# A recommendation tower on one core: TensorE's order after the look-ups rewritten, the last round of gathers taken gather by gather

## What was changed

TensorE's loop with the look-ahead of two rounds is replaced by an order written out. The seven early rounds are multiplied first; from then on each round is transposed and multiplied in turn, with the `back` and the layers of the tile before between the rounds. Tile 2's `back`, `layer1` and `layer2` all stand ahead of round 14's products. Eight transposes of the identity (`keep_warm`) follow; then each gather of the last round has a semaphore of its own, is transposed into a bank of its own as it lands, is copied by ScalarE (gathers 0 and 2) or VectorE (1 and 3), and its 16 products follow. All other rounds are copied by ScalarE alone. The orders of ScalarE and VectorE follow TensorE's, and the wait for tile 2's second layer and that layer itself are gone from the last tile's code.

```diff
--- before.py
+++ after.py
@@ -41,9 +41,9 @@
 
 TURN_AFTER = {2: 0, 3: 1, 4: 2, 6: 3, 7: 4, 8: 5, 9: 6}
 EARLY = len(TURN_AFTER)
-AHEAD = 2
 W1_AFTER = 4
 WARM = 16
+WAIT_WARM = 8
 
 
 def tower(nc, ids, hot_ids, dense, hot_tables, table_rows, w1, b1, w2, b2, w3, out):
@@ -118,7 +118,10 @@
         rows_in = [sem(f"rows_in{r}") for r in range(ROUNDS)]
         weights_in, biases_in = sem("weights_in"), sem("biases_in")
         blocks_up = sem("blocks_up")
-        dve_blocks, act_blocks = sem("dve_blocks"), sem("act_blocks")
+        act_blocks = sem("act_blocks")
+        last_rows_in = [sem(f"last_rows_in{n}") for n in range(BLOCK)]
+        last_blocks_up = sem("last_blocks_up")
+        dve_last_blocks, act_last_blocks = sem("dve_last_blocks"), sem("act_last_blocks")
         grams_up = sem("grams_up")
         turned_ready, packed = sem("turned_ready"), sem("packed")
         back_up, pairs_ready = sem("back_up"), sem("pairs_ready")
@@ -132,20 +135,18 @@
 
         LAST = TILES - 1
 
-        def on_act(r):
-
-            return r < EARLY or r % 2 == 1
-
-        def act_done(r):
-            return sum(on_act(q) for q in range(r + 1))
-
-        def dve_done(r):
-            return r + 1 - act_done(r)
-
         def block(r):
             t, q = divmod(r, TILE_ROUNDS)
             dst = feats_t[:, t, ROUND * q:ROUND * (q + 1), :, 0:COLD].rearrange("d j s f -> d (j s) f")
             return dst, block_ps[r % 2][:, :].rearrange("d (b f) -> d b f", f=COLD)
+
+
+        last_block_ps = [block_ps[0], block_ps[1], gram_ps[TILES % 2][:, 0, :], gram_ps[TILES % 2][:, 1, :]]
+
+        def last_block(n):
+            j = ROUND * (TILE_ROUNDS - 1) + (ROUND // BLOCK) * n
+            dst = feats_t[:, TILES - 1, j:j + ROUND // BLOCK, :, 0:COLD].rearrange("d j s f -> d (j s) f")
+            return dst, last_block_ps[n][:, 0:P].rearrange("d (b f) -> d b f", f=COLD)
 
         def grams(t, first, last):
             whole = gram_ps[t % 2][:, :, 0:HALF_SUB * FEATS].rearrange("p h (j g) -> p g h j", g=FEATS)
@@ -202,7 +203,7 @@
                 nc.gpsimd.indirect_dma_start(
                     emb[:, k, :], None, table_rows,
                     bass.IndirectOffsetOnAxis(ap=rows_at[:, k:k + 1], axis=0),
-                ).then_inc(rows_in[k // BLOCK], 16)
+                ).then_inc(rows_in[k // BLOCK] if k < GATHERS - BLOCK else last_rows_in[k % BLOCK], 16)
 
         @engines.vector
         def _(dve):
@@ -243,10 +244,6 @@
                 low_part(j)
                 onehots(j, range(HALF, DVE_LOOKS))
 
-            def empty_block(r):
-                dve.wait_ge(blocks_up, r + 1)
-                nc.vector.tensor_copy(*block(r)).then_inc(dve_blocks, 1)
-
             def turn(t):
                 dve.wait_ge(grams_up, TILE_ROUNDS * (t + 1))
                 if t > 0:
@@ -265,20 +262,17 @@
                                                accum_out=y_all[:, t:t + 1]).then_inc(y_ready, 1)
 
             dve.wait_ge(biases_in, 16 * 3)
-            for r in range(ROUNDS):
-                t, q = divmod(r, TILE_ROUNDS)
-                ahead = r + AHEAD
-                if EARLY <= ahead < ROUNDS and not on_act(ahead):
-                    empty_block(ahead)
-                if q == TILE_ROUNDS - 1:
-                    turn(t)
-                if q == TILE_ROUNDS - 1 and 0 < t < LAST:
-                    layer3(t - 1)
+            for t in range(LAST):
+                turn(t)
+                layer3(t)
+            for n in range(1, BLOCK, 2):
+                dve.wait_ge(last_blocks_up, n + 1)
+                nc.vector.tensor_copy(*last_block(n)).then_inc(dve_last_blocks, 1)
+            turn(LAST)
             dve.wait_ge(turned_ready, 2 * TILES)
             nc.vector.tensor_copy(*pairs_of(1, 2)).then_inc(last_packed[1], 1)
             dve.wait_ge(last_back_up, 2)
             nc.vector.tensor_copy(pairs_t[0:CHUNK, 1, :], last_back_ps[1]).then_inc(last_pairs_ready[1], 1)
-            layer3(LAST - 1)
             layer3(LAST)
 
         @engines.scalar
@@ -355,17 +349,23 @@
                                          ).then_inc(h1_ready, 1)
 
             act.wait_ge(biases_in, 16 * 3)
-            for r in range(ROUNDS):
-                t, q = divmod(r, TILE_ROUNDS)
-                ahead = r + AHEAD
-                if EARLY <= ahead < ROUNDS and on_act(ahead):
-                    empty_block(ahead)
-                if q == 0 and t > 0:
-                    pack(t - 1)
-                if q == 1 and t > 0:
-                    back(t - 1)
-                if q == 2 and t > 0:
-                    layer1(t - 1)
+            pack(0)
+            back(0)
+            empty_block(EARLY)
+            layer1(0)
+            for t in range(1, LAST):
+                r = TILE_ROUNDS * (t + 1)
+                pack(t)
+                empty_block(r)
+                empty_block(r + 1)
+                back(t)
+                layer1(t)
+                empty_block(r + 2)
+                if t < LAST - 1:
+                    empty_block(r + 3)
+            for n in range(0, BLOCK, 2):
+                act.wait_ge(last_blocks_up, n + 1)
+                nc.scalar.copy(*last_block(n)).then_inc(act_last_blocks, 1)
 
             act.wait_ge(turned_ready, 2 * LAST + 1)
             act.wait_ge(back_up, LAST)
@@ -375,7 +375,6 @@
             for c in (0, 2):
                 act.wait_ge(last_back_up, c + 1)
                 nc.scalar.copy(pairs_t[0:CHUNK, c, :], last_back_ps[c]).then_inc(last_pairs_ready[c], 1)
-            act.wait_ge(h2_up, LAST)
             for n in range(N1):
                 act.wait_ge(last_h1_up, n + 1)
                 nc.scalar.activation(h1[:, n, :], last_h1_ps[n], ACT.Relu,
@@ -419,30 +418,31 @@
             def turn_block(r):
                 pe.wait_ge(rows_in[r], 16 * BLOCK)
                 if r >= 2:
-                    if on_act(r - 2):
-                        pe.wait_ge(act_blocks, act_done(r - 2))
-                    else:
-                        pe.wait_ge(dve_blocks, dve_done(r - 2))
+                    pe.wait_ge(act_blocks, r - 1)
                 for n in range(BLOCK):
                     last = nc.tensor.transpose(block_ps[r % 2][:, P * n:P * (n + 1)], emb[:, BLOCK * r + n, :],
                                                ident[:, :])
                 last.then_inc(blocks_up, 1)
 
+            def products(t, js):
+                for j in js:
+                    half, i = divmod(j, HALF_SUB)
+                    for s in range(GROUP):
+                        one = feats_t[:, t, j, s, :]
+                        last = nc.tensor.matmul(gram_ps[t % 2][SUB * s:SUB * s + FEATS, half, FEATS * i:FEATS * (i + 1)],
+                                                one, one, start=True, stop=True)
+                return last
+
             def gram_round(r):
                 t, q = divmod(r, TILE_ROUNDS)
-                if on_act(r):
-                    pe.wait_ge(act_blocks, act_done(r))
-                else:
-                    pe.wait_ge(dve_blocks, dve_done(r))
+                pe.wait_ge(act_blocks, r + 1)
                 if q == 0 and t >= 2:
                     pe.wait_ge(turned_ready, 2 * (t - 1))
-                for k in range(ROUND):
-                    half, i = divmod(ROUND * q + k, HALF_SUB)
-                    for s in range(GROUP):
-                        one = feats_t[:, t, ROUND * q + k, s, :]
-                        last = nc.tensor.matmul(gram_ps[t % 2][SUB * s:SUB * s + FEATS, half, FEATS * i:FEATS * (i + 1)],
-                                                one, one, start=True, stop=True)
-                last.then_inc(grams_up, 1)
+                products(t, range(ROUND * q, ROUND * (q + 1))).then_inc(grams_up, 1)
+
+            def keep_warm(times):
+                for k in range(times):
+                    nc.tensor.transpose(back_ps[:, k % BLOCK, :], ident[:, :], ident[:, :])
 
             def back(t):
                 pe.wait_ge(packed, t + 1)
@@ -475,8 +475,7 @@
                 up.then_inc(h2_up, 1)
 
             pe.wait_ge(ident_set, 1)
-            for k in range(WARM):
-                nc.tensor.transpose(back_ps[:, k % BLOCK, :], ident[:, :], ident[:, :])
+            keep_warm(WARM)
             for j in range(HOT):
                 look_up(j)
                 if j in TURN_AFTER:
@@ -486,23 +485,48 @@
             pe.wait_ge(dense_placed, 1)
             pe.wait_ge(gram_blank, 1)
             pe.wait_ge(weights_in, 16 * (K1 + 1))
-            for r in range(ROUNDS):
-                t, q = divmod(r, TILE_ROUNDS)
-                if EARLY <= r + AHEAD < ROUNDS:
-                    turn_block(r + AHEAD)
+            for r in range(EARLY):
                 gram_round(r)
-                if q == 1 and t > 0:
-                    back(t - 1)
-                if q == 2 and t > 0:
-                    layer1(t - 1)
-                if q == 3 and t > 0 and t < LAST:
-                    layer2(t - 1)
+            back(0)
+            layer1(0)
```

(35 more changed lines are left out.)

## The program it belongs to

```python
e = jnp.stack([tbl_0[ids[:, 0]], ..., tbl_25[ids[:, 25]]], axis=1)      # 512 x 26 x 128
combined = jnp.concatenate([e, r_dense_x[:, None, :]], axis=1)          # 512 x 27 x 128
interact = jnp.einsum('bfd,bgd->bfg', combined, combined)
z = interact[:, _TRIU_I, _TRIU_J]                                       # 512 x 351
h = jnp.concatenate([z, r_dense_x], axis=1)                             # 512 x 479
h = jnp.maximum(h @ W_top1 + b_top1, 0.0)                               # 512 x 512
h = jnp.maximum(h @ W_top2 + b_top2, 0.0)                               # 512 x 256
y = h @ W_top3                                                          # 512 x 1
```

## Baseline

| what | value |
|---|---|
| time, median of 3 runs | 117.86 us (117.46 to 118.77) |
| the profiled execution | 117.69 us, its span 115.9 us |
| PE busy (TensorE matmul) | 93.6 us, 81% |
| POOL busy (GpSimd) | 69.8 us, 60% |
| DVE busy (VectorE) | 54.4 us, 47% |
| ACT busy (ScalarE) | 51.9 us, 45% |
| chain that ended last, by engine | POOL 58%, issue 17%, PE 13%, DMA 6%, DVE 3% |

### Profiler output for the unedited kernel

One profiled execution on the slowest core, in us unless ns is written; L12 is line 12 of the kernel. 1 busy time (PEld: TensorE's weight loads), 2 busy tenths in 40 slices (PEclk: granted clock), 3 DMA queues, 4 the chain that ended last, 5 costly groups with the idle time before them and its releaser, 6 DMA issues.

```text
span 115.9 us, 3290 instructions
## 1 busy us (share of the span) xinstructions
PE 93.6 (81%) x1436; PEld 77.2 (67%) x1436; DVE 54.4 (47%) x114; ACT 51.9 (45%) x81; POOL 69.8 (60%) x70
## 2 busy tenths in 40 slices
PE   4769979999999997976559999372999709996990
PEld 4658756887868874755448997251998407984980
DVE  3299949989999989500140206300203700025202
ACT  4083897789987988741023043030023202134130
POOL 2177878787777877777677677677777730000000
PEclk9999999999999999999955899999589995999999
DMA  2899674998999683122122212112112110000000
GB/s 65 244 362 337 208 221 164 240 341 273 218 326 354 238 320 118 48 59 59 51 58 61 51 45 72 47 51 68 50 47 66 51 47 6 0 6 0 0 0 1
DMA packets 6670, 14.40 MB, mean 124 GB/s; under 512 B 1920, under 2 KB 2176, under 8 KB 6656
## 3 DMA queue, kind: packets, MB, share of 16 engines
q1 hardware_dynamic: 4464, 9.74, 25.9%
q0 software_dynamic: 2048, 4.20, 13.3%
q10 hardware_dynamic: 144, 0.26, 1.1%
HBM read 14.19 MB, written 0.00 MB: 122 GB/s over the span
## 4 chain that ended last, share of the span: by engine, by line
POOL 58%; issue 17%; PE 13%; DMA 6%; DVE 3%; POOLq 1%; DVEq 0%
POOL emb L202 58%; DMA ids_sb<-ids 4%; PE gram_ps L519 2%; DMA emb<-table_rows,rows_at 2%; PE gram_ps L443 2%; PE mlp_ps L474 2%; PE mlp_ps L525 2%; PE back_ps L464 1%; PE mlp_ps L464 1%; POOLq L53 1%; PE block_ps L427 1%; PE back_ps L452 1%; DVE turned L254 1%; PE mlp_ps L461 1%; DVE turned L256 0%
## 5 line engine op out<-in xcount | busy, mean ns | idle before, releaser
L202 POOL DMA_INDIRECT emb<-table_rows,rows_at x64 | 69.2, 1081 | 23.2 <-issue 19.2
L223 DVE TENSOR_SCALAR onehot<-hot_ids_all,row_of 128x512 fp32r<-128x512 int32 x70 | 28.8, 480 | 0.2 <-DMA hot_ids_all<-hot_ids 0.2
L399 PE MATMUL gram_ps<-onehot,table_hi 128*128 128x512 f32 x80 | 23.4, 414 | 2.1 <-ACT table_hi L320 1.5
L409 PE MATMUL gram_ps<-onehot,table_lo 128*128 128x512 f32 x80 | 22.5, 404 | 0.3
L254 DVE STREAM_TRANSPOSE turned<-gram_ps 128x672 f32<-128x672 f32 x4 | 3.5, 884 | 33.8 <-PE gram_ps L443 33.8
L427 PE MATMUL block_ps<-ident,emb 128*128 128x128 f32 x64 | 11.3, 305 | 9.6 <-DMA emb<-table_rows,rows_at 9.6
L399 PEld LDWEIGHTS gram_ps<-onehot,table_hi 128*128 128x128 f32 x80 | 14.9, 195 | 6.2 <-ACT table_hi L320 1.9
L409 PEld LDWEIGHTS gram_ps<-onehot,table_lo 128*128 128x128 f32 x80 | 15.2, 195 | 4.7 <-DVE table_lo L231 1.6
L443 PE MATMUL gram_ps<-feats_t 128*27 128x27 f32 x1024 | 14.4, 202 | 4.8 <-issue 3.8
L443 PEld LDWEIGHTS gram_ps<-feats_t 128*27 128x27 f32 x1024 | 11.9, 113 | 8.5 <-issue 6.4
L427 PEld LDWEIGHTS block_ps<-ident,emb 128*128 128x128 f32 x64 | 8.4, 156 | 11.8 <-DMA emb<-table_rows,rows_at 10.8
(11 more groups left out here) (50 smaller groups left out, 74.1 us busy)
## 6 DMA issues: line engine op xcount, KB each, us to landing
table<-tbl SPq DMA_DIRECT2D x9, 512.0 KB, 4.0
hot_ids_all<-hot_ids SPq DMA_DIRECT2D x9, 256.0 KB, 5.5
emb<-table_rows,rows_at POOLq DMA_INDIRECT x64, 3.8
w_sb<-w SPq DMA_DIRECT2D x4, 256.0 KB, 5.3
table<-tbl SPq DMA_DIRECT2D x2, 256.0 KB, 4.9
w_sb<-w SPq DMA_DIRECT2D x1, 512.0 KB, 4.9
hot_ids_all<-hot_ids ACTq DMA_DIRECT2D x1, 256.0 KB, 4.5
dense_sb<-dense SPq DMA_DIRECT2D x1, 256.0 KB, 6.5
```

Source lines behind the costliest of these rows:

```text
L202: nc.gpsimd.indirect_dma_start(emb[:, k, :], None, table_rows, bass.IndirectOffsetOnAxis(ap=rows_at[:, k:k + 1], axis=0),).then_inc(rows_i ...
L223: nc.vector.tensor_scalar(onehot[v][:, c, :], hot_ids_all[:, j, :], row_of[:, c:c + 1], None, ALU.is_equal).then_inc(dve_onehots, 1)
L399: nc.tensor.matmul(look_ps[v], table_hi[v][:, c, :], onehot[v][:, c, :], start=(c == 0), stop=False)
L409: last = nc.tensor.matmul(look_ps[v], table_lo[v][:, c, :], onehot[v][:, c, :], start=False, stop=(c == LOOKS - 1))
```

## Timing with the edit

Slower: a run takes 1.8% more time than it did.

The kernel after takes 119.3 us in the median of 20 runs, the kernel before 117.88 us in as many beside it; the ratio is 1.018, with a 95% interval of 1.012 to 1.024. The forecast was 110.0. The profiled execution after took 118.05 us, its span is 116.2.

The account below looks back on a forecast made before the run. The prediction took TensorE's order to set the end, with the last gathers landing unchanged at 95.4 us. Tile 3's turn 5.9 us earlier plus 1.97 off the tail gave 117.86 - 7.9 = 110.0 us, range 108.4 to 112.2.

Parts of the forecast that it names:

- From block 13 to the end of round 14's products: TensorE's work ahead of the last round, tile 2's layers included: forecast from 85.4 to 95.5 us, 10.1 us.
- The eight warming transposes: Added on TensorE between round 14's products and the last round: forecast to take 1.0 us, to 96.5.
- From the last round's transposes to tile 3's turn: Transposes, last copy and last quarter of products: forecast 1.3 us, the turn beginning near 97.8, 5.9 us earlier than 103.67.
- Taking tile 2's second layer out of the tail: In the chain ahead of tile 3's first layer: moving that layer earlier was to save 1.97 us.
- TensorE's start on block 13: Ahead of the end: forecast near 85.4 us, when round 13's gathers land, after a wait of TensorE.
- The way to slower that was named: Waits between rounds leave the clock at 0.50 through tile 2's layers and tail: adds some 11 us, near 121; slower 0.03.

## Afterwards

### Why the prediction was wrong

The prediction said 110.0 us, 7.9 us faster; measured are 119.3 us, 1.8% slower (1.2 to 2.4). Almost all of its terms held, and one failed: the time at which TensorE begins the last stretch.

**What held.** From block 13 to the end of round 14's products the forecast gave 10.1 us (85.4 to 95.5); it took 9.5 (94.13 to 103.59). The eight warming transposes were put at 1.0 us on the path and took 1.03. From the last round's transposes to tile 3's turn 1.3 us were forecast; by the chain it took 1.26 (104.62 to 105.88). Taking tile 2's second layer out of the tail was to give 1.97 us; from the turn to the end of the span it went from 12.2 to 10.3 us.

**What failed.** The forecast set TensorE's start on block 13 by the landing of the gathers, 85.4 us, "after a wait of TensorE". In the kernel after it came there at 94.13, 8.7 us later; counted from the first product of pairs, where the look-ups end, it came after 43.6 us instead of 33.2. Between 50 and 106 us it waited for no gather, where it had waited 8.6 us for gathers before. The last blocks had landed at 93.8 and were taken up at about 104.4. A new order at the end can give back only what the work ahead of it leaves; I costed what follows 85.4 and took for granted that the work from the first product to there, which the same diff rewrites, would still keep up with the gathers. It did not.

**The main cause: TensorE fell behind in the rewritten part ahead of the end, at two places, each worth some 6 us by itself.**

- *ScalarE's order.* The packing of a tile's pairs, which must wait for VectorE's turn, was put ahead of the copy of the next tile's first block, and all blocks after round 6 now go through ScalarE, where VectorE had copied rounds 8, 10, 12 and 14, the first blocks of both tiles among them. So TensorE stood 2.7 us ahead of round 8's products and 2.7 us ahead of round 12's; in the timeline of the kernel after (L335 is the packing, L311 the copy) the packing ends at 77.66, the copy at 78.16, the products start at 78.21. With the copy put ahead of the packing, and nothing else, the kernel took 113.4 us instead of 119.3.

```profile
76.87 0.79 ACT L335 COPY pairs<-turned 128x351 f32<-128x351 f32 x1 [4.15 <-DVE turned L253]
...
77.56 0.60 ACT L311 COPY feats_t<-block_ps 128x512 f32<-128x512 f32 x1
...
78.21 0.98 PE L432 MATMUL gram_ps<-feats_t 128*27 128x27 f32 x64 [2.71 <-ACT feats_t L311]
```

- *The front.* The seven early rounds in a row stopped three times, 5.5 us in all, against 3.8 us in two stops before. The granted clock fell to 0.50 and stayed there 13.6 us instead of 6.8, and tile 0's first layer took 6.3 us instead of 3.7. A wait of 1.2 us for that layer's results came on top, since ScalarE copied block 7 ahead of them. No block had been transposed ahead: round 8's products ended 28.7 us after the first product, where the kernel before had them at 21.2 with two more blocks turned. With the front alone back in its earlier order the kernel took 113.3 us; in its profile the stops are 3.1 us, the first layer takes 3.7, and the wait for its results is gone.

With both undone, and the new end kept, it took 111.4 us (0.949 of the kernel before, 0.918 to 0.979). The two costs overlap, since 5.9 and 6.0 us alone make 8 together: in the earlier order of the front round 8's block is copied in time, but TensorE then stands 2.4 us for the packing itself, so only round 12's wait is left for the exchange to take. By the medians the two places thus account for 7.9 of the 9.3 us between forecast and result. What the new end gives when TensorE comes to it in time no run shows: with both undone TensorE came to block 13 36.5 us after the first product, where the forecast needed 33.2, and in that profiled execution, whose look-ups ended late, it took the last gather up some 6.7 us after its landing.

**The way to slower that was named.** The prediction put it in the clock alone, through tile 2's layers and the whole tail, at 121 us. The clock was indeed low, but in the front (56.1 to 69.7 us) and around block 13 (94 to 97), and at 1.00 from 98 us on. With plain products put among the seven rounds the clock stayed at 1.00 in the front, and the time did not fall (120.1 us, 0.995 to 1.031 of the kernel before): the added products took 6.3 us themselves, and the stops shrank by only 4.5. In its profile the seven rounds, tile 0's layers and round 7 were still done 2.1 us sooner, which puts the gain of the full clock there near 3.9 us, an estimate that the time does not bear out. How much of the front's 6 us is clock, how much stops and how much the lost look-ahead is therefore not settled.

**What could have been read.** In the kernel before, the chain of waits runs along GpSimd up to the last landing because TensorE had caught up with the gathers: it was busy without a gap from 59.4 to 73.4 us, and first stood waiting for one until 75.4. Its spare time from there to the last landing was three waits of 2.1, 3.0 and 3.4 us, and only the first two lie ahead of 85.4. The new order wants more done by then: at 85.4 the kernel before was still in tile 1's first layer, with round 11 (87.63), tile 1's second layer and round 12 (91.09) to come, all of which now stand ahead of block 13.

```profile
75.42 0.66 PE L427 MATMUL block_ps<-ident,emb 128*128 128x128 f32 x4 [2.07 <-DMA emb<-table_rows,rows_at]
...
80.45 0.66 PE L427 MATMUL block_ps<-ident,emb 128*128 128x128 f32 x4 [2.98 <-DMA emb<-table_rows,rows_at]
...
87.63 0.79 PE L443 MATMUL gram_ps<-feats_t 128*27 128x27 f32 x64
88.35 1.99 PE L474 MATMUL mlp_ps<-w_sb,h 128*128 128x256 f32 x8
...
91.09 0.98 PE L443 MATMUL gram_ps<-feats_t 128*27 128x27 f32 x64
```

With the 1.7 us left of the first layer (to 87.09) that is some 5.4 us of work for 5.1 us of waits, an estimate from these lines, so the forecast's start on block 13 left hardly any room for a delay. A copy that stands behind a turn and a packing (0.9 + 0.2 + 0.5 + 0.8 us in the kernel before) then costs that at once. The order of ScalarE's queue had to be followed for rounds 7 to 12, as was done for the end.

### What to carry to other kernels

When a diff rewrites an engine's whole order, cost it from its first changed instruction, and ask at each hand-over whether the engine still arrives before the data; an end that waits for data can be improved only as long as the work ahead of it has slack. In a queue that runs in order, a copy that the bottleneck waits for goes ahead of work that itself waits for another engine: here that exchange of two lines was worth 5.9 us of 119.3. Taking the look-ahead out of a loop exposes the whole hand-over of transposes, copy and products (0.7 us a round here) even where nothing else goes wrong.

### What the hardware showed that I had not expected

In the seven rounds in a row, small products with a weight load each, TensorE stopped for 1.4 to 2.2 us after every 128 or so, and the profile names no releaser. With one product of 128x512 (1.05 us) after every 64, the same rounds had 1.0 us of such waits instead of 5.5. That fits instructions that arrive too slowly: the profile lists 11 transfers of the instruction queue with 0.18 MB, 16 KB each, and one of them starts at 51.8, at 56.0 and at 59.5 us, while the products go on at 54.28, 58.29 and 61.74, each time 2.2 to 2.5 us behind it. The Trainium skill, page "Runtime: NRT & Kernel Launch", section "Instruction fetch mechanics", says that an engine's instructions are fetched in blocks of 16 KiB, 256 instructions, and that the fetch is hidden behind their issue. The block agrees with the transfers here, and with 128 products of two instructions each; if the stops are this fetch, it is not hidden here, as they last up to 2.2 us. That they are this fetch is argued from the filled rounds and from the times of the transfers, not shown by a run that changed the fetch alone.
